# Weaving half of an output projection and router into the mixture-of-experts stage

## The diff under test

- The output projection is cut after chunk 5. Chunks 6 to 8 are projected after the router of chunks 0 to 5, and chunks 9 to 11 behind the first feed of the MoE. The loop with the projection leaves the second program block, so that block ends at the writes of y.
- The router runs for chunks 0 to 5 in front of the MoE. The other six chunks are turned, copied and given logits inside MoE units 5 to 7 and 10 to 12 (normalised a unit earlier, logits a unit later); their top-2 choice is spread over units 14 to 18 and their weights over 19 to 23 (before: 4 to 12 for the latter).
- The choice for the first half is no longer under router work of the second half.
- In each chunk the shared expert, which needs no routing weights, is unit 0 rather than unit 4.
- Loads of block 1's weights move to the front of the MoE's DMA queue, ahead of the zero fills of `slots`.

Cut to its core, with pieces in the order of the file:

```diff
-                pe.wait_ge(ldo, 32)
-                for h in range(2):
-                    pe.wait_ge(y_in[h], 16 * T96)
-                    for j in range(NT // 6):
-                        n = NT // 6 * h + j
-                        if n >= len(TOK):
-                            pe.wait_ge(tok_ok, n - len(TOK) + 1)
-                        for t in range(3):
-                            last = nc.tensor.matmul(bank[TOK[n % len(TOK)]][:, t * P:(t + 1) * P],
-                                                    ytok[:, (3 * n + t) * P:(3 * n + t + 1) * P], wo[:],
-                                                    start=True, stop=True)
-                        last.then_inc(tok_ps, 1)
...
-            for i in range(TRIPS3):
-                for u in range(6):
-                    pe.wait_ge(xn3[u // 3], 3 * i + u % 3 + 1)
-                    if i:
-                        pe.wait_ge(xl3, u + 1)
-                    for t in range(3):
-                        last = nc.tensor.transpose(bank[CB[u]][:, t * P:(t + 1) * P],
-                                                   xn[u // 3][:, 3 * (u % 3) + t, :], ident)
-                    last.then_inc(tr3, 1)
-                    if u:
-                        logits(i, u - 1)
-                    if (i, u) == (1, 4):
-                        pe.wait_ge(spl3, 1)
-                        pe.wait_ge(xl3, 7)
-                        weights_transposed(0)
-                logits(i, 5)
...
+        def rstd3(pool, g):
+            pool.wait_ge(var3, g + 1)
+            norm_rstd(GT, g, P, rs3)
+            if g != 1:
+                pool.wait_ge(rs3, g + 1)
+                nc.gpsimd.tensor_tensor(nmr3[g][:], sm[g][:, 4, :], rstd[g][:], ALU.mult).then_inc(nm3, 1)
...
+            rstd3(pool, 0)
+            rstd3(pool, 1)
+            for h in range(2):
+                pool.wait_ge(y_in[h], 16 * T96)
...
+        def front_vector(dve, f):
+            def apply(n):
+                dve.wait_ge(rs3, 2)
+                for t in tiles3(n):
+                    ins = nc.vector.tensor_scalar(xn[1][:, t - GT, :], R[:, t, :], sm[1][:, 4, t - GT:t - GT + 1],
+                                                  rstd[1][:, t - GT:t - GT + 1], ALU.subtract, ALU.mult)
+                ins.then_inc(xnd, 1)
+            dve.wait_ge(split_h, 1)
+            nc.vector.tensor_tensor(gu_w[1][:], wstage[:], gu_w[0][:].bitcast(F32), ALU.subtract).then_inc(wlo, 1)
+            dve.wait_ge(ldr, 16)
+            for n in range(FRONT):
+                residual3(dve, n)
+                if n:
+                    stats3(dve, f, n - 1)
+            stats3(dve, f, FRONT - 1)
+            low_halves3(dve, 0)
+            low_halves3(dve, 1)
+            for n in range(3, FRONT):
+                apply(n)
+            for n in range(2, FRONT):
+                low_halves3(dve, n)
+            keep_logits(dve, 0)
+            keep_logits(dve, 1)
+            dve.wait_ge(lg3, 2)
             d = Steps(dve, dve3b)
-            choose(d, 0)
+            for part in range(4):
+                choose(d, 0, part)
             weigh(d, 0)
-            for g in range(2, NG):
-                low_halves3(g)
-                keep_logits(g)
-            dve.wait_ge(lg3[1], 2)
-            choose(d, 1)
+            for n in range(FRONT, FRONT + 3):
+                residual3(dve, n)
+                stats3(dve, f, n)
...
+        def normalised3(act, n):
+            g = n // 3
+            act.wait_ge(nm3, 1 if g == 0 else g)
+            if g >= 2:
+                act.wait_ge(tr3, 3 * (g - 1))
+            for t in tiles3(n):
+                i = t % GT
+                ins = nc.scalar.activation(xn[g % 2][:, i, :], R[:, t, :], ACT.Identity,
+                                           bias=nmr3[g][:, i:i + 1], scale=rstd[g][:, i:i + 1])
+            ins.then_inc(xna, 1)
+        def copies3(act, n):
+            act.wait_ge(tr3, n + 1)
+            if n >= 2:
+                act.wait_ge(lm3, n - 1)
+            nc.scalar.activation(front_xT(n), turn_bank(n)[:, :CH], ACT.Copy)
+            nc.scalar.activation(xTH[:, CH * n:CH * (n + 1)], turn_bank(n)[:, :CH], ACT.Copy).then_inc(xt3, 1)
+        def exponent3(act, h, at):
+            act.wait_ge(sl3, h + 1)
+            nc.scalar.activation(ex8[h], d8[h], ACT.Exp).then_inc(ex3, 1)
+            nc.scalar.activation(once[0:1, at:at + 1], konst[0:1, K_ID:K_ID + 1], ACT.Silu)
+        def front_scalar(act):
+            normalised3(act, 0)
+            normalised3(act, 1)
+            copies3(act, 0)
+            normalised3(act, 2)
+            for n in range(1, FRONT):
+                copies3(act, n)
+            exponent3(act, 0, 0)
...
+        def project_out(pe, n):
+            for t in range(3):
+                last = nc.tensor.matmul(bank[OUT_AT[n]][:, t * P:(t + 1) * P],
+                                        ytok[:, (3 * n + t) * P:(3 * n + t + 1) * P], wo[:],
+                                        start=True, stop=True)
+            last.then_inc(tok_ps, 1)
+        def turned3(pe, n):
+            if n // 3 == 1:
+                pe.wait_ge(xnd, n - 2)
+            else:
+                pe.wait_ge(xna, n + 1 if n < 3 else n - 2)
+            if n == 9:
+                pe.wait_ge(lg3, 3)
+            if n >= FRONT:
+                pe.wait_ge(xl3, n)
+            elif n >= 2:
+                pe.wait_ge(xl3, n - 1)
+            for t in tiles3(n):
+                last = nc.tensor.transpose(turn_bank(n)[:, (t - 3 * n) * P:(t - 3 * n + 1) * P], xn[n // 3 % 2][:, t % GT, :], ident)
+            last.then_inc(tr3, 1)
+        def logits3(pe, n):
+            pe.wait_ge(xt3, n + 1)
+            if n >= FRONT:
+                pe.wait_ge(xl3, n + 1)
+            for t in range(3):
+                k = 3 * (n % 3) + t
+                last = nc.tensor.matmul(LOGIT_AT[n // 3][:, k * E2:(k + 1) * E2], front_xT(n)[:, t * P:(t + 1) * P],
+                                        rt2[:], start=True, stop=True)
+            last.then_inc(lm3, 1)
+        def front_tensor(pe):
+            pe.wait_ge(ldo, 32)
+            for n in range(FRONT):
+                if n in (0, CHUNKS // 2):
+                    pe.wait_ge(y_in[n // (CHUNKS // 2)], 16 * T96)
+                if n >= 4:
+                    pe.wait_ge(tok_ok, n - 3)
+                project_out(pe, n)
+            pe.wait_ge(ld2, 16 * LOADS2)
+            for n in range(FRONT):
+                turned3(pe, n)
+                if n:
+                    logits3(pe, n - 1)
+            logits3(pe, FRONT - 1)
+            pe.wait_ge(y_in[1], 16 * T96)
+            pe.wait_ge(tok_ok, FRONT)
+            project_out(pe, 6)
+            project_out(pe, 7)
+            pe.wait_ge(xl3, FRONT - 1)
+            project_out(pe, 8)
...
-            return u % NB2 == NB2 - 1
+            return u % NB2 == 0
+        def of_expert(u):
+            return (u - 1) % NB2
...
-        LATE_W = (4, 6, 8, 10, 12)
+        LATE_W = (19, 20, 21, 22, 23)
+        TURN_AT = {5: 6, 6: 7, 7: 8, 10: 9, 11: 10, 12: 11}
+        LOGITS_AT = {u + 1: n for u, n in TURN_AT.items()}
+        NORMAL_AT = {u - 1: n for u, n in TURN_AT.items()}
+        RSTD3_AT = {2: 2, 7: 3}
+        KEEP_AT = {9: 2, 14: 3}
+        CHOOSE_AT = {14: 0, 15: 1, 16: 2, 17: 3}
+        EXP_AT, WEIGH_AT = 15, 18
...
-                pe.wait_ge(wz3, 1)
+                pe.wait_ge(wz3, 2)
+                pe.wait_ge(wlo, 1)
+                pe.wait_ge(tok_ok, 4)
...
+                    if u == 0:
+                        pe.wait_ge(spl3, 1)
+                        for b in range(EARLY):
+                            if b >= 2:
+                                pe.wait_ge(cH3, b - 1)
+                            weights_transposed(b)
+                        pe.wait_ge(xl3, FRONT)
+                        project_out(pe, 9)
+                        for n in (10, 11):
+                            pe.wait_ge(tok_ok, n - 3)
+                            project_out(pe, n)
+                    if u in LOGITS_AT:
+                        logits3(pe, LOGITS_AT[u])
+                    if u in TURN_AT:
+                        if TURN_AT[u] == FRONT:
+                            pe.wait_ge(tok_ok, 9)
+                        turned3(pe, TURN_AT[u])
                     if u in LATE_W:
                         b = EARLY + LATE_W.index(u)
                         pe.wait_ge(spl3, 2)
-                        pe.wait_ge(cH3, b)
+                        pe.wait_ge(xl3, CHUNKS)
+                        if b > EARLY:
+                            pe.wait_ge(cH3, b)
                         weights_transposed(b)
...
+                weights_copy(act, 0)
                 silu(0)
+                for b in range(1, EARLY):
+                    weights_copy(act, b)
                 for u in range(UNITS + LAG + 1):
                     if u + 1 < UNITS:
                         silu(u + 1)
+                    if u in NORMAL_AT:
```

(156 more changed lines are left out.)

95 lines of the change are left out of this document (23 added, 72 removed).

## The program it belongs to

```python
# block 0, mixer: y has 16 channels a token
y = sigmoid(q) * einsum("iw,bhwd->bhid", exp(w_bias), exp_k * v) / einsum("iw,bhwd->bhid", exp(w_bias), exp_k)
x = x + einsum("bhwd,cd->bhwc", y, out_w) + out_b          # output projection
# block 0, feed-forward: 8 experts of 64 hidden, top 2, and one shared expert
t = layernorm(x)
probs = softmax(t @ router); top2 -> combine[n, e]
shared = silu(t @ shared_gate) * (t @ shared_up) @ shared_down
routed = einsum("ne,end->nd", combine, einsum("enh,ehd->end", silu(gate) * up, W_down))
x = x + shared + routed
...
# block 1: attention over 576 tokens of each image, then a top-1 router with capacity
```

## The kernel as it stood

| | us |
|---|---|
| three runs | 412.84, 414.68, 414.94 |
| median | 414.68 |
| the profiled execution, its own time | 417.66 |
| its span in the profile | 415.9 |
| TensorE / VectorE / ScalarE / GpSimd busy | 355.0 / 276.2 / 151.5 / 172.1 |
| first router transposes on the chain of waits | 67.83 |
| last router logits on it begin, end | 89.80, 92.21 |
| first down projection of the MoE on it begins; last group of them begins | 101.24; 201.18 |

### Profiler output for the unedited kernel

One profiled execution on the slowest core, in us unless ns is written; L12 is line 12 of the kernel. 1 busy time (PEld: TensorE's weight loads), 2 busy tenths in 40 slices (PEclk: granted clock), 3 DMA queues, 4 the chain that ended last, 5 costly groups with the idle time before them and its releaser, 6 DMA issues.

```text
span 415.9 us, 6347 instructions
## 1 busy us (share of the span) xinstructions
PE 355.0 (85%) x2077; PEld 304.3 (73%) x2077; DVE 276.2 (66%) x901; ACT 151.5 (36%) x327; POOL 172.1 (41%) x188
## 2 busy tenths in 40 slices
PE   5975594999999999999979999997998973999870
PEld 4975684998788788878769999997897631973420
DVE  4836894876235576685567778674747685469997
ACT  2221153445443334433634555843644500320000
POOL 4860044003468854764108701001074763007773
PEclk9999555558999999999968999997999688899996
DMA  8941152915434334460011101110010113951335
GB/s 182 277 135 29 32 203 100 412 34 146 109 92 109 78 76 108 111 142 3 1 30 36 30 10 36 37 37 0 2 47 13 38 49 109 329 199 44 110 88 158
DMA packets 29502, 39.29 MB, mean 94 GB/s; under 512 B 4544, under 2 KB 24833, under 8 KB 29206
## 3 DMA queue, kind: packets, MB, share of 16 engines
q1 hardware_dynamic: 24958, 32.05, 28.2%
q0 software_dynamic: 1728, 3.54, 2.7%
q10 hardware_dynamic: 2784, 3.29, 2.3%
HBM read 22.92 MB, written 12.93 MB: 86 GB/s over the span
## 4 chain that ended last, share of the span: by engine, by line
PE 54%; POOL 9%; DVE 7%; issue 5%; ACT 5%; DMA 3%; POOLq 0%; SPq 0%; DVEq 0%; ACTq 0%
PE ps L901 9%; PE ps L1896 8%; POOL xn L1310 4%; PE ps L877 4%; PE ps L878 4%; PE ps L879 4%; PE ps L728 3%; PE ps L2044 3%; PE ps L1864 2%; PE ps L1876 2%; POOL wide L1310 2%; POOL slots L1278 2%; PE ps L738 2%; PE ps L2056 1%; PE ps L717 1%
## 5 line engine op out<-in xcount | busy, mean ns | idle before, releaser
L832 POOL TENSOR_TENSOR xe_all<-wide,wstage 128x384 f32<-128x384 f32 x48 | 48.2, 1007 | 65.6 <-ACT wstage L985 52.2
L159 POOL TENSOR_TENSOR rstd<-sm,neg_half 128x9 f32<-128x9 f32 x10 | 18.0, 1804 | 90.6 <-DVE sm L153 72.4
L1896 PE MATMUL ps<-V,wide 128*128 128x129 f32 x400 | 54.2, 286 | 0.0
L1028 DVE TENSOR_TENSOR xe_all<-ps,xe_all 128x384 f32<-128x384 f32 x48 | 26.7, 557 | 40.5 <-POOL xe_all L832 40.4
L985 ACT ACTIVATE wstage<-ps 128x384 f32<-128x384 f32 (+1 forms) x60 | 29.3, 489 | 65.1 <-PE ps L879 65.1
L1896 PEld LDWEIGHTS ps<-V,wide 128*128 128x128 f32 x400 | 51.2, 201 | 0.1
L901 PE MATMUL ps<-xe_all,wd 128*128 128x384 f32 x120 | 48.2, 484 | 0.0
L877 PE MATMUL ps<-wide,gu_w 128*128 128x384 f32 x108 | 46.8, 433 | 0.7 <-DVE xe_all L1028 0.7
L1940 PE MATMUL ps<-ew,xTd 128*128 128x512 f32 x72 | 37.3, 655 | 3.6 <-DVE R L1607 3.5
L1607 DVE SCALAR_TENSOR_TENSOR R<-ps,dense_w,R 128x128 f32<-128x128 f32 x144 | 38.3, 342 | 1.3 <-PE ps L1940 1.1
L1278 POOL DMA_INDIRECT slots<-xn,sidx x27 | 26.6, 986 | 28.7 <-DVE sidx L1488 21.5
(11 more groups left out here) (268 smaller groups left out, 781.0 us busy)
## 6 DMA issues: line engine op xcount, KB each, us to landing
wide<-combine_w SPq DMA_DIRECT2D x22, 384.0 KB, 5.1
slots<-xe_all SPq DMA_DIRECT2D x7, 768.0 KB, 8.1
xe_all<-slots SPq DMA_DIRECT2D x16, 192.0 KB, 3.9
slots<-wide ACTq DMA_DIRECT2D x16, 192.0 KB, 3.0
xall<-in_x SPq DMA_DIRECT2D x8, 288.0 KB, 6.3
out<-R SPq DMA_DIRECT2D x9, 192.0 KB, 2.2
Q<-sQK SPq DMA_DIRECT2D x8, 144.0 KB, 2.4
K<-sQK SPq DMA_DIRECT2D x8, 144.0 KB, 2.5
```

The costliest lines, as they stand in the source:

```text
L832: nc.gpsimd.tensor_tensor(t4[v % 2], cB[c % 2][:, u % NB2, :], s4[u % 2], ALU.mult).then_inc(t_ok, 1)
L1896: last = nc.tensor.matmul(bank[6 + k // 3][:, k % 3 * (C + 1):(k % 3 + 1) * (C + 1)], PT[n % 2][:, jk, i0:i0 + P], V[n % 2][:, jk, :], sta ...
```

## On the chip

Run time went up by 4.3%.

The changed kernel takes 431.94 us (median of 4 runs, 431.73 to 432.33) against 414.15 us before, measured beside it: 17.8 us more, a ratio of 1.0434 with a 95% interval of 1.0403 to 1.0465. It is slower.

The account below looks back on a forecast made before the run. TensorE was taken to bound the kernel from the output projection to the end of the MoE. The terms -6.5 - 3.4 + 2 + 2.5 = -5.4 us gave 409.3 us, likeliest 409 us, range 402 to 417 us.

Parts of the forecast that it names:

- The moved half of the router runs at full clock, a gain of 6.5 us: Router matmuls moved into the MoE: 13 us at half clock, estimated to take half of that at full clock, gaining 6.5 us.
- The idle gap between projection and router shrinks from 6.4 to 3 us, a gain of 3.4 us: TensorE before the router: only three chunks precede the first group's moments and the block ends elsewhere, gaining 3.4 us.
- The open top-2 choice of the first half costs 2 us: Before the first expert pair: choice and weights through DRAM lie open, mostly filled by projection and first shared unit; 2 us charged.
- Waits in queue order in the woven units cost 2.5 us: Six woven MoE units: ScalarE needs 3.0 us a unit, TensorE about 2.8; with slack between and waits, 2.5 us charged.
- The counter-case of the prediction: MoE ends slower: open weights' way through DRAM plus 1 us lost per woven unit add some 10 us, 419 us; slower 0.18.
- Its other condition: Ahead of the first expert pair: the weights' way through DRAM stays open by 6 us more.

## Review

### Why the prediction was wrong

The prediction was 409 us, faster by 5.4 us. The kernel became slower by 17.8 us, to 431.94 us against 414.15. The main cause is a closed loop through the programs of ScalarE, VectorE and TensorE in the six units into which the router was woven; it cost some 13 us. The second cause is the top-2 choice of the second half inside the MoE, some 5 us. And the front gained less than was counted. Times inside the MoE are told below by the return of a chunk: the start of the transposes that bring a finished chunk back to the tokens' layout, once in five units.

- **"The moved half of the router runs at full clock, a gain of 6.5 us": right in kind, a little too large.** In front, six chunks of logits and transposes took 8.0 + 5.3 us at a granted clock of 0.50; the six in the MoE took 4.8 + 3.6 us. The gain is 4.9 us.
- **"The idle gap between projection and router shrinks from 6.4 to 3 us, a gain of 3.4 us": the gap did, the gain did not come.** TensorE's idle time before the first transposes is now 3.7 us. But its idle time before the projection grew from 5.5 to 8.2 us, so the two are 11.9 us together, as before. The prediction looked only at the end of the program block that went away and not at the one that now lies ahead of the projection. Before, TensorE began to project at 45.76 us, when the first half of y had arrived. Now the projection stands behind the end of the block that writes y, and so behind the writes of both halves: ScalarE issues the last of them until 47.21 us, and TensorE begins at 48.09. On the chain the router's transposes start at 60.55 instead of 67.83 us, but that is the half of the projection (7.8 us) which now comes later.
- **"The open top-2 choice of the first half costs 2 us": about right as far as it can be seen.** The projection of chunks 6 to 8 fills that gap; TensorE waited 0.3 us for those weights, and up to 97 us no wait of GpSimd is put down to their transfer through DRAM. What they cost the first units in all was not separated.
- **"Waits in queue order in the woven units cost 2.5 us": this is the step that failed.** They cost some 13 us. The prediction compared busy time with room, 3.0 us of ScalarE a unit against 2.8 of TensorE, and took ScalarE's load as the danger. ScalarE was busy for only 8.55 of 19 us in that stretch. What counted was the length of a dependent chain against the distance at which its steps were laid: normalise, two copies, low half, logits, transposes and the gate that releases the next SiLU took 4.89 us a turn, and each turn had one unit, about 1.7 us, to hide in. The loop showed as 7.9 us in which TensorE waited for the low half, and as lost clock behind these waits. With ScalarE's copies put ahead of its normalising and nothing else changed, a turn took 3.74 us and the kernel took 424.87 us, 7.1 less. With the same steps laid two units apart, the wait for the low half vanished, the kernel took 423.98 us, and by the return of chunk 2 (the last milestone before the choice tells there) that kernel was 14.0 us ahead of the changed one; 1.25 us of these belong to the choice, since chunk 1 to chunk 2 takes 9.50 us in the changed kernel, with the choice among those units, and 8.25 with router and choice both put in front. That leaves 12.8 us, good to about 1.2: three traces with the same code up to there have the return of chunk 1 at 127.54, 128.75 and 130.00 us.
- **A term that was not in the sum at all: the choice of the second half.** It had run ahead of the MoE, under TensorE's router work. Inside the MoE its steps stand in VectorE's program between the hidden products, and its exponential brings two table loads of 1283 ns into ScalarE's program between the SiLUs. Chunk 1 to chunk 3 took 24.66 us instead of 16.50. With the router alone put in front it took 24.67 us, and with the choice in front too 19.53; so the choice costs 5.1 us. The remaining 3.0 us are put down to the eighteen transposes of the weights, the only work of the second half left there, which before had their place in chunks 0 and 1. The choice is a long chain too: from its first step to the last, VectorE took from 130.12 to 141.41 us inside the MoE, against 71.81 to 77.38 for the first half in front, and TensorE came to the weights 2.7 us too early. With the transposes of the weights laid two units later that wait went, and the way from chunk 1 to chunk 5 was 3.1 us shorter in the trace; without the exponential the stretch was 2.4 us shorter. Both shorten the same wait, so the two do not add up, and neither moved the time beyond its interval: how the 5.1 us divide stays open.
- **The counter-case of the prediction, 1 us lost in each woven unit and 419 us, was right in one of its two conditions, and too small there.** 12.8 us over six units are 2.1 us each. Its other condition, 6 us more for the weights' way through DRAM, shows nowhere: TensorE waited 0.3 us for them.

The sum in measured terms at the return of chunk 3: -5.3 (the head start, read with the steps two units apart, up to chunk 2) + 12.8 (the closed loop) + 5.1 (the choice) + 3.0 (transposes that moved there) = +15.6 us; the traces differ by 15.7 there and by 16.0 at chunk 10. These terms are differences between the same few traces, so their sum is bound to come near and proves little by itself. The head start is smaller than it looks: 3.0 of the 5.3 us are only the weights' transposes that had not come yet. That leaves some 2.3 us, where the prediction counted 6.5 + 3.4 - 2 = 7.9. So even without the loop and the choice the change would have brought little by these traces.

Of the whole 17.8 us the traces show less: from chunk 10 to the end they take 215.2 us before and 213.3 after, so their spans differ by 14.1 us. The profiled execution of before was slower than its median (417.66 against 414.15 us); where it lost that is not resolved, and so neither is the remainder.

A part of the loss is lost clock. Between 110 and 129 us, where TensorE was busy for 13.97 of 19 us, its granted clock was 0.91 on average; before, it was 1.00 from 100 to 160 us, where TensorE was busy throughout. In the timeline of the changed kernel the experts' matmuls that follow the wait of 2.0 us ending at 103.25 us took 0.52 us each, where 0.34 us is usual.

The Trainium skill (ScalarE: Activation LUTs, What ACT_TABLE_LOAD costs) gives about 1283 ns for the load itself, and the trace agrees with 1283 ns each. It adds a drain that makes about 2.66 us of every switch. In the changed kernel the exponential starts 1.29 us after the start of its load and the second load 0.34 us after that, so no further wait shows in the rows of this case:

```profile
131.49 1.28 ACT L701 ACT_TABLE_LOAD   x1
132.78 0.32 ACT L701 ACTIVATE ex<-d 128x144 f32<-128x144 f32 x1
133.12 1.28 ACT L702 ACT_TABLE_LOAD   x1
```

### What to carry to other kernels

When a dependent chain through several engines is woven into a pipelined loop, compare its length along the queues' program order with the distance between its steps, not the engines' busy time with the room left: 4.89 us in units of 1.7 us cost 13 us though no engine was full. Lay producer and consumer further apart (two units apart, with two more to the logits, ended the waits here), and put what others wait for ahead of what can wait. Work taken from a full engine's front may also have hidden something else; here the choice of the experts lost its cover and cost 5 us in its new place. And when a boundary between program blocks is moved, look at both sides of it: here the wait that went behind the projection came back ahead of it, 2.7 us each.

### What was unexpected of the hardware

Three of VectorE's small operations on two inputs in SBUF stretched while GpSimd ran its multiplication. In front, with GpSimd idle, the product of a mask with priorities (128 x 144) took 308 ns; in the MoE of the changed kernel two of them took about 1 us, and a sum of two masks 1.04 us instead of 0.31. Each ended 0.16 us after GpSimd's instruction did. The timelines of VectorE and of GpSimd, changed kernel:

```profile
131.54 0.29 DVE L527 TENSOR_TENSOR w<-lg,col 128x144 f32<-128x144 f32 x1
131.86 1.01 DVE L529 TENSOR_TENSOR w<-w,konst 128x144 f32<-128x144 f32 x1
```

```profile
131.70 1.01 POOL L862 TENSOR_TENSOR xe_all<-wide,wstage 128x384 f32<-128x384 f32 x1 [1.50 <-DVE xe_all L1100]
```

The Trainium skill (SBUF — State Buffer, Who interferes with whom) says that a VectorE instruction with two SBUF inputs contends with a GpSimd instruction that reads SBUF; the trace agrees, with 1.01 us against 0.31.

The recorded clock is not always to be trusted by itself. In the two runs with the copies first and with the steps two units apart, the granted clock between 60 and 80 us reads 1.00, and TensorE's busy time there is 19.44 and 19.45 us, as in the changed kernel at a recorded 0.50 (19.44 us); the logits took 349 ns in all three. The run with router and choice in front reads 1.00 there too, again with logits of 349 ns. There the durations were believed.
